# A mixer and a mixture of experts in one block, with four shared sets ahead of the routed tiles

**Trace summary.** The page is one execution under the profiler, slowest core; times in us unless marked ns, Lnnn a source line. Parts: engine busy times, 40 slices in busy tenths (PEclk is TensorE's granted clock), DMA queues, the critical chain, the costliest instruction groups (busy, mean ns, idle before and its releaser), DMA issues. The chain is left out here.

```text
span 765.2 us, 14086 instructions
## 1 busy us (share of the span) xinstructions
PE 682.7 (89%) x4102; PEld 584.7 (76%) x4102; DVE 560.0 (73%) x1147; ACT 405.8 (53%) x898; POOL 461.1 (60%) x800
## 2 busy tenths in 40 slices
PE   3668999999999998999998774996999999999597
PEld 2537778887788887887876553785999999997486
DVE  5346888878989789987788662785677777756864
ACT  4574576866767768577566322833443334433131
POOL 4313756747588887688885865634555566646800
PEclk9888999999999999999999986998999999999999
DMA  6100001121130221120300105653555444317631
GB/s 208 28 1 1 0 28 57 56 76 43 56 105 8 84 84 55 41 99 1 111 29 17 40 22 188 202 136 97 169 174 176 117 123 121 106 52 300 249 100 66
DMA packets 39737, 69.42 MB, mean 91 GB/s; under 512 B 5485, under 2 KB 29422, under 8 KB 39408
## 3 DMA queue, kind: packets, MB, share of 16 engines
q1 hardware_dynamic: 33184, 51.60, 20.4%
q0 software_dynamic: 6480, 16.92, 6.7%
HBM read 39.91 MB, written 29.51 MB: 91 GB/s over the span
## 5 line engine op out<-in xcount | busy, mean ns | idle before, releaser
L995 DVE SCALAR_TENSOR_TENSOR acc<-bank,vecs,acc 128x509 f32<-128x509 f32 x144 | 107.6, 748 | 12.1 <-ACT acc L889 7.9
L1864 POOL DMA_INDIRECT picked_outputs<-stage,dest x71 | 69.6, 980 | 65.2 <-DVE stage L1822 64.9
L368 POOL DMA_INDIRECT sorted_tokens<-xn,slot x64 | 67.7, 1058 | 19.2 <-issue 14.3
L803 PEld LDWEIGHTS bank<-xdt,mix 128*128 128x128 f32 x512 | 62.5, 192 | 15.9 <-issue 15.9
L1697 ACT ACTIVATE sv<-ebank 128x176 f32<-128x176 f32 x71 | 22.5, 317 | 90.4 <-PE ebank L1586 90.4
L818 PE MATMUL bank<-wo_n,yt 128*128 128x256 f32 x256 | 67.0, 409 | 1.4 <-ACT yt L903 1.4
L803 PE MATMUL bank<-xdt,mix 128*128 128x128 f32 (+1 forms) x512 | 60.8, 272 | 0.0
L818 PEld LDWEIGHTS bank<-wo_n,yt 128*128 128x128 f32 x256 | 50.8, 204 | 9.8 <-ACT yt L903 2.2
L1809 DVE TENSOR_TENSOR sv<-ebank,sv 128x176 f32<-128x176 f32 x71 | 24.3, 342 | 39.2 <-ACT sv L1697 39.2
L1178 POOL TENSOR_TENSOR y<-y,xd 128x512 f32<-128x512 f32 x32 | 40.8, 1274 | 18.7 <-DVE y L1037 18.2
L1163 POOL TENSOR_TENSOR xcd<-xdt,decay 128x512 f32<-128x512 f32 x32 | 35.8, 1119 | 24.7 <-PE bank L794 16.7
(11 more groups left out here) (275 smaller groups left out, 2284.4 us busy)
## 6 DMA issues: line engine op xcount, KB each, us to landing
stage<-sorted_tokens SPq DMA_DIRECT2D x71, 130.0 KB, 2.1
u_ln<-u_in SPq DMA_DIRECT2D x8, 512.0 KB, 4.1
u_res<-u_in SPq DMA_DIRECT2D x8, 512.0 KB, 4.4
wr_h<-picked_outputs SPq DMA_DIRECT2D x8, 512.0 KB, 13.5
x_between_phases<-x_kept SPq DMA_DIRECT2D x6, 512.0 KB, 3.0
normalised_between<-xt SPq DMA_DIRECT2D x6, 512.0 KB, 5.2
ws_raw<-normalised_between SPq DMA_DIRECT2D x6, 512.0 KB, 6.9
x_in<-x_between_phases SPq DMA_DIRECT2D x6, 512.0 KB, 10.7
```

What stands on the lines that cost most here:

```text
L368: G.indirect_dma_start(self.xs_d, bass.IndirectOffsetOnAxis(self.slot[:, j, at:at + 1], 0), self.xn[:, b, c, :], None).then_inc(self.scatt ...
L803: last = nc.tensor.matmul(bank[5][:, cols], mix[:, j % 2, h, :], xdt[:, j % 2, cols], start=True, stop=True)
L995: sig(V.scalar_tensor_tensor(acc[:, g, late:], bank[g][:, 0:TOK - late], vecs[:, tap:tap + 1], acc[:, g, late:], ALU.mult, ALU.add), conv_ ...
L1864: G.indirect_dma_start(y_d, bass.IndirectOffsetOnAxis(dest[:, t:t + 1], 0), yo[:, t % DEEP, :], None, bounds_check=2 * PICK - 1, oob_is_er ...
```

**Old kernel.**

| | before |
|---|---|
| time, median of 3 | 772.82 us (771.45 to 778.07) |
| profiled execution, own time | 766.93 us |
| profiled execution, span | 765.2 us |
| PE busy | 682.7 us (89%) |
| DVE busy | 560.0 us (73%) |
| POOL busy | 461.1 us (60%) |
| ACT busy | 405.8 us (53%) |
| mean granted clock of TensorE | 0.96 of full speed |

**Computes.**

```python
# u: (4, 1024, 256) float32
h = layernorm(u)
zxbcdt = h @ in_proj_w.T                       # z 512, x 512, B 128, C 128, dt 8
xBC = silu(causal_conv(xBC, 4 taps))
y = ssd(x, B, C, softplus(dt), A)              # state passed along each sequence
y = rms((y + D * x) * silu(z)) * norm_w
x1 = u + y @ out_proj_w.T
t = layernorm(x1)                              # 4096 tokens x 256
out = silu(t @ sw1) * (t @ sw3) @ sw2          # shared expert, all tokens, width 352
scores = softmax(t @ gate_w); weights, indices = top_k(scores, 2)
out += sum over the 2 picked of 8 experts: weight * (silu(t @ rw1[e]) * (t @ rw3[e]) @ rw2[e])   # width 176
return x1 + out
```

**Modification.** The two blocks become one: each engine goes from its last mixer piece straight to the second phase, behind waits for the last set's output `x1_ready` (PE also for the slots of the routing before the last). The operands that both phases split share one place (`wide_h`, `wide_l`, `xnt_h`, `xnt_l`), and the first split of the shared weights and the set of rows 6 move to the end of the mixer (H), with the constants of the tile tables. FRONT becomes a list for each engine, with pieces of the next set in it, and the last step of the mixer gets lists of its own (LAST). The lists of the steady steps stay as they are (BODY). EARLY goes from 3 to 4 shared sets ahead of the routed tiles. The second scatter of the last set reads a second copy of its rows, `xn_twin`, which ACT writes into free space of `stage`.

```diff
-        FRONT = "X0 L0 Z0 Z1 N0 Z2 Z3 D0 B0 I0 B1 I1 G0 V0 B2 I2 B3 I3 B4 I4 B5 I5 S0 E0 S1 C0 S2 S3"
+        FRONT = {
+            "PE": "X0 Z0 Z1 Z2 Z3 B0 B1 B2 B3 G0 B4 B5 E0 S0 S1 A0+ S2 Y0+ X0+ S3 Z0+ A1+",
+            "ACT": "X0 Z0 Z1 Z2 Z3 D0 B0 B1 B2 B3 G0 B4 N0 B5 E0 S0 C0 S1 A0+ S2 X0+ S3 Z0+ A1+ A2+",
+            "DVE": "X0 L0 D0 B0 B1 B2 N0 B3 G0 B4 B5 L0+ A0+",
+            "POOL": "B0 D0 L0 B1 V0 B2 I0 B0+ B3 I1 L0+ I2 I3 I4 A0+ B4 Y0+ A1+ W0+ Y1+ A2+ I5 B5",
+        }
...
+        LAST = {
+            "PE": "A2 Y1 T0 Y2 O0 M0 A3 T1 K0 O1 Y3 T2 O2 T3 O3 R1",
+            "ACT": "H0 T0 H1 H2 Q0 M0 O0 A3 T1 O1 T2 R0 H3 O2 T3 O3",
+            "DVE": "Y0 A1 A2 P0 Y1 T0 Q0 H0 Y2 T1 H1 A3 T2 K0 R0 H2 Y3 T3 R1 H3 R2",
+            "POOL": "P0 T0 Y2 W1 W2 Y3 A3 T1 T2 O0 W3 O1 O2 T3 O3 H0",
+        }
...
-            step(piece, FRONT, -1, 1, NS)
-            step(piece, " ".join(x for x in ORDER[name].split() if x.endswith("+")), -1, 1, NS)
-            for s in range(NS):
-                step(piece, ORDER[name], s // 2, s % 2, NS - 1 - s)
-        block = ctx.enter_context(nc.Block())
+            step(piece, FRONT[name], -1, 1, NS)
+            for s in range(NS - 1):
+                step(piece, BODY[name], s // 2, s % 2, NS - 1 - s)
+            step(piece, LAST[name], (NS - 1) // 2, 1, 0)
...
-        EARLY = 3
+        EARLY = 4
...
         GAP = {
-            "PE": "H00 H01 H02 D00 M K H10 H11 D01 R H12 D02 H20 N D10 H21 D11 H22 D12 D20 D21 D22",
-            "ACT": "X0 W0 S00 S01 W1 G00 S02 X1 Q M G01 G02 R W2 S10 S11 G10 X2 S12 W3 S20 G11 S21 G12 G20 "
-                   "S22 G21 W4 G22 X3",
-            "DVE": "X0 W0 G00 P G01 L00 G02 Q X1 W1 L01 K R0 L02 R1 G10 G11 L10 W2 X2 F0 R2 L11 G12 G20 T "
-                   "L12 L20 G21 W3 L21 F1 G22 W4 L22 X3 F2",
-            "POOL": "U51 U60 P C U61 U70 U71",
+            "PE": "H00 H01 D00 H02 H10 H11 D01 M H12 K D02 D10 H20 R H21 D11 D12 H22 D20 N D21 H30 H31 D22 "
+                   "H32 D30 D31 D32",
+            "ACT": "S00 S01 G00 W1 G01 W2 X1 S02 S10 Q M S11 G02 G10 X2 V G11 R S12 G12 S20 W3 S21 W4 G20 "
+                   "S22 X3 G21 S30 G22 G30 S31 S32 G31 X4 G32",
+            "DVE": "P G00 L00 G01 L01 X1 Q G02 W1 W2 G10 L02 K L10 G11 R0 X2 F0 R1 L11 G12 G20 L12 R2 F1 L20 "
+                   "G21 L21 X3 G22 T L22 W3 G30 F2 L30 G31 G32 L31 W4 L32 X4 F3",
+            "POOL": "U50 P U51 U60 U61 U70 V",
         }
...
-            load_weights(1)
-            load_weights(2)
             for par in range(2):
-                sp.wait_ge(x1_stored[par].handle, 16 * (NS // 2 - 1))
                 sp.wait_ge(r.xt_stored[par].handle, 16 * (NS // 2 - 1))
             conv_done(sp, 0)
             load_raw(1)
             load_raw(2)
+            need(sp, r.x1_ready, NS - 1, CH)
+            load_weights(1)
+            load_weights(2)
...
+            need(pe, r.x1_ready, NS - 1, CH)
+            need(pe, r.route, len(ROUTED) - 2, r.R_SLOT)
             play(GAP["PE"], pieces)
...
+            def scatter_twin():
+                last = NS - 1
+                need(pool, r.route, len(ROUTED) - 1, r.R_SLOT)
+                need(pool, twin_ready, 0, CH)
...
+                for c in range(CH):
+                    at = last * CH + c
+                    G.indirect_dma_start(xs_d, bass.IndirectOffsetOnAxis(r.slot[:, 1, at:at + 1], 0),
+                                         xn_twin[:, c // 2, c % 2, :], None).then_inc(r.scattered[last % 2].handle, 16)
```

More of the change, by code:

```diff
@@ L138, in __init__ @@
         self.ws_raw = sb("ws_raw", [P, 3, SB * DM])
+        self.wide_h = sb("wide_h", [P, KD, WIN], F32R)
+        self.wide_l = sb("wide_l", [P, KD, WIN], F32R)
+        self.xnt_h = sb("xnt_h", [P, KD, TOK], F32R)
+        self.xnt_l = sb("xnt_l", [P, KD, TOK], F32R)
+        self.sixteens = sb("sixteens", [P, E])
+        self.earlier = sb("earlier", [P, E, E])
+        self.tile_no = sb("tile_no", [P, 1])
+        self.tile_base = sb("tile_base", [P, E])
+        self.starts = sb("starts", [P, NS * CH])
+        self.iota_p = sb("iota_p", [P, 1], I32)
+        self.iota_s = sb("iota_s", [P, NS * CH], I32)
+        self.blank = sb("blank", [P, W])
         self.gate_w = sb("gate_w", [P, KD, E])
@@ L172, in __init__ @@
         self.x1_ready = sem("x1_ready", CH, ahead=True)
+        self.z_ps = sem("z_ps", 2 * CH)
+        self.b_ps = sem("b_ps", NB)
+        self.wh_ready = sem("e_wh_ready")
+        self.wl_ready = sem("e_wl_ready")
+        self.xth_ready = sem("xth_ready", KD)
+        self.xtl_ready = sem("xtl_ready", KD)
+        self.tile_consts = sem("tile_consts")
         self.gate_in = sem("gate_in")
@@ L176, in __init__ @@
         self.consts = sem("r_consts")
+        self.tile_step = sem("tile_step")
         self.stats_ready = sem("r_stats_ready", CH)
@@ L192, in __init__, with shared_weights, scalar_split, vector_split @@
         self.scattered = [sem(f"scattered{k}") for k in range(2)]
+    def shared_weights(self, k):
+        at = slice(k * SB * DM, (k + 1) * SB * DM)
+        return flat(self.wide_h[:, :, :])[:, at], flat(self.wide_l[:, :, :])[:, at], self.ws_raw[:, k, :]
+    def scalar_split(self, act, j):
+        A = self.nc.scalar.activation
+        need(act, self.z_ps, self.NS - 1, 2 * CH)
+        need(act, self.b_ps, self.NS - 1, NB)
+        if j < 3:
+            if j == 0:
+                act.wait_ge(self.raw_in.handle, 48)
+            hi, _, src = self.shared_weights(j)
+            sig(A(hi, src, ACT.Copy), self.wh_ready)
+        else:
+            need(act, self.xt_ready, self.NS - 2, KD)
+            for k in range(KD):
+                sig(A(self.xnt_h[:, k, :], self.xt[:, 0, k, :], ACT.Copy), self.xth_ready)
+    def vector_split(self, dve, j):
+        V = self.nc.vector
+        if j < 3:
+            hi, lo, src = self.shared_weights(j)
+            dve.wait_ge(self.wh_ready.handle, j + 1)
+            sig(V.tensor_tensor(lo, src, hi.bitcast(F32), ALU.subtract), self.wl_ready)
+        else:
+            for k in range(KD):
+                need(dve, self.xth_ready, 0, k + 1)
+                sig(V.tensor_tensor(self.xnt_l[:, k, :], self.xt[:, 0, k, :], self.xnt_h[:, k, :].bitcast(F32),
+                                    ALU.subtract), self.xtl_ready)
     def tensor_piece(self, pe, kind, m, banks, small, wait_x, wait_small):
@@ L397, in constants, with tile_constants, step, settled @@
         pool.sem_inc(self.consts.handle, 1)
-def mixer(nc, NS, u_v, win, wo, vec, w1, w3, w2, x1_d, x1_stored, r):
+    def tile_constants(self, pool):
+        G, base = self.nc.gpsimd, self.base
+        made = [0]
+        def step(ins):
+            ins.then_inc(self.tile_step.handle, 1)
+            made[0] += 1
+        def settled():
+            pool.wait_ge(self.tile_step.handle, made[0])
+        step(G.memset(self.blank[:, :], 0.0))
+        step(G.memset(self.earlier[:, :, :], 1.0))
+        for e in range(E):
+            step(G.memset(self.sixteens[:, e:e + 1], float(e * FE // RB)))
+        step(G.iota(self.iota_p[:, :], [[0, 1]], 0, channel_multiplier=1))
+        step(G.iota(self.iota_s[:, :], [[P, self.NS * CH]], 0, channel_multiplier=0))
+        settled()
+        step(G.affine_select(out=self.earlier[:, :, :], in_=self.earlier[:, :, :], compare_op=ALU.is_gt, fill=0.0,
+                             base=0, pattern=[[1, E], [-1, E]], channel_multiplier=0))
+        step(G.tensor_copy(self.tile_no[:, :], self.iota_p[:, :]))
+        step(G.tensor_copy(self.starts[:, :], self.iota_s[:, :]))
+        settled()
+        step(G.tensor_scalar(self.tile_base[:, :], self.tile_no[:, 0:1].to_broadcast([P, E]), float(P), None,
+                             ALU.mult))
+        step(G.tensor_scalar(self.blank[:, DM:DM + 1], self.tile_no[:, :], float(2 * self.PICK), None, ALU.add))
+        settled()
+        step(G.tensor_tensor(self.tile_base[:, :], self.tile_base[:, :], base[:, :], ALU.add))
+        settled()
+        pool.sem_inc(self.tile_consts.handle, 2)
+def mixer(nc, NS, u_v, win, wo, vec, w1, w3, w2, x1_d, x1_stored, r, block):
     ctx = ExitStack()
@@ L411, in mixer @@
         ident, neg_half, x1, x1_ready = r.ident, r.neg_half, r.x1, r.x1_ready
-        win_h = sb("win_h", [P, KD, WIN], F32R)
-        win_l = sb("win_l", [P, KD, WIN], F32R)
+        win_h, win_l, xnt_h, xnt_l, z_ps, b_ps = r.wide_h, r.wide_l, r.xnt_h, r.xnt_l, r.z_ps, r.b_ps
         wo_n = sb("wo_n", [P, KI, DM])
@@ L432, in mixer @@
         xn = sb("xn", [P, CH, DM])
-        xnt_h = sb("xnt_h", [P, KD, TOK], F32R)
-        xnt_l = sb("xnt_l", [P, KD, TOK], F32R)
         sz = sb("sz", [P, 2, CH, DI])
@@ L511, in mixer @@
         xntl_ready = sem("xntl_ready", KD)
-        z_ps = sem("z_ps", 2 * CH)
         dt_copied = sem("dt_copied", CH)
         z_ready = sem("z_ready", 2 * CH)
-        b_ps = sem("b_ps", NB)
         acc_ready = sem("acc_ready", NB)
@@ L560, in mixer @@
         res_loaded = [sem("res_loaded0"), sem("res_loaded1")]
```

(93 more changed lines are left out.)

**Effect.** The edit saved 3.6% of the run time.

| | before | after |
|---|---|---|
| time, median of 4 | 773.21 us (771.45 to 778.07) | 746.57 us (740.50 to 747.52) |
| ratio after / before, 95% interval | | 0.9643 (0.9584 to 0.9702) |
| profiled execution, own time | 766.93 us | 747.52 us |
| profiled execution, span | 765.2 us | 745.8 us |

The medians differ by 26.6 us and the two spans by 19.4 us. The traces can place only the 19.4 us; the rest is taken up in the part that begins with Why.

The account below looks back on a forecast made before the run. PE was taken as the bound, busy 682.7 of 765.2 us, so only its idle time could be won. The terms 12 + 4 + 4 - 2 = 18 us put the median of 772.8 at about 755 us, range 743 to 769.

Parts of the forecast that it names:

- The handover, 12 us won of 14: Between mixer and second phase: PE's waits of 4.00 us for routing and 10.09 us at the block boundary shrink, winning 12 us.
- Moving a set from the end to the stretch ahead of the tiles is neutral: Fourth shared set moved ahead of the routed tiles: costs the same PE time there, about 12.6 us, so no net change.
- The stretch up to the tiles, 4 us of waits filled: Before the routed tiles: earlier routing and second row copy remove the 3.45 us wait, small waits may fill; 4 us won.
- The tail loses 2 us: At the kernel's end: one set less covers loads and additions of the picked outputs, so 2 us lost.
- The start, 4 us: At the kernel's start: convolution matmuls moved ahead fill the 5.95 us wait for a_f; 4 us won, as VectorE limits too.
- The slower end, routed weights loaded too late: About 782 us: late routed weights hold up shared sets 15 us, shorter tail waits another 10 us; chance of slower 0.10.

**Why the forecast of a gain was right, and too small.**

The forecast was 755 us from 772.8, a gain of 18 us made of four terms; the time fell to 746.6 us, by 26.6 us. The main cause is idle time of TensorE (PE): in the two traces it fell from 82.5 to 64.3 us, 18.2 of the 19.4 us between their spans. At the handover between the two phases, from the first chunk of the last set to the first shared matmul, 10.2 us of idle time went away, ahead of that 4.7 us, and behind the routed tiles 4.0 us. The stretch between the first shared matmul and the first tile idled 8.9 us before and after, but holds a set more now; without that set about half to two thirds of the gain would have been lost again: with three sets in the new order the kernel took 759.1 us, and with three sets in the old order 764.7 us.

- **The handover, 12 us won of 14: right.** From the first chunk of the last set it was 11.9 us in the traces, 10.2 us of idle time and 1.7 us of faster matmuls, at a mean granted clock of 0.93 and not 0.85; the forecast had no term for the clock. Three edits share the gain. With a block boundary put back the kernel took 751.1 us; with the boundary and the split of the shared weights behind it, 759.4 us; with the routing of set 6 ahead of the last chunk again, 750.8 us, and PE's wait of 4.00 us returned exactly.
- **Moving a set from the end to the stretch ahead of the tiles is neutral: this step failed.** It counted a set as the same 12.6 us of PE in either place, which holds only where PE is the limit. Ahead of the tiles it was not: the last routing, its scatters and the padding rows are a chain of their own. With three sets in the new order, the tiles started 62.5 us after the first shared matmul, and with four 67.4 us, so the fourth set cost 4.9 us there and not 12.6: it added 11.8 us of busy time and took away 6.9 us of idle time, nearly all of it the 6.6 us that PE had waited for the first tile. At the end it gave back 17.0 us (77.03 to 60.06), 3.3 us of them idle time, for which the set and the new lists of the end were not told apart. Together that is worth 12.1 us, and the timed kernels differ by 12.5 us. What the set would be worth behind the late handover of the kernel before was not run.
- **The stretch up to the tiles, 4 us of waits filled: this step failed too.** The wait for the first tile fell from 3.45 to 0.72 us, but over the stretch PE idles 8.9 us before and after. The stretch is 1.9 us shorter than the kernel before would give (56.76 plus 12.6, less 67.44), and that is matmul time, at a granted clock of 0.95 and not 0.91. The idle time stayed because the handover had moved: the old lists, reached 13 us earlier, stood 10.7 us at the transposes of the last routing in the run with three sets in the old order, waiting for the scatters of set 5. The second copy of the rows was credited with a part of this. It was not tried alone; in the trace of after, the last scatter's issue ends at 512.9 us and the first tile's load waits until 524.2 us, and follows the last weight split. So it can hardly have been on the path of the four sets.
- **The tail loses 2 us: wrong in sign.** Beyond the moved set the rest got 4.2 us shorter, 4.0 us of it idle time. PE still stands behind DVE, which adds the picked outputs, but for 3.7 us and not 5.5.
- **The start, 4 us: right in idle time, under-sized in the timed runs.** Up to the last set's first chunk PE idled 4.7 us less than before. The trace shows a lead of 3.3 us at the second step of the mixer and of 1.7 us later, 1.5 us having gone to one wait for the routing arithmetic between 192 and 208 us. With the old start list back the kernel took 753.7 us, 7.2 us more. The profile of before shows a fast start: at the same matmul on `st` it was 4.8 us ahead of the profiled execution of the kernel with the old list back, which was granted a lower clock there. That goes with the gap between 3.3 and 7.2 us; with one trace of each kernel the cause is not shown.
- **The slower end, routed weights loaded too late: not borne out.** With one block they cost PE 2.2 us, at the second set. With two blocks that wait grew to 5.2 us, so the mechanism exists. The terms named for it, 15 and 10 us on 755, give 780 us and not 782.

At the handover the parts add up: measured from the last chunk, boundary and split cost 8.9 us when undone and the last step 4.2 us, 13.1 of 13.4 us. Over the kernel they do not. Undone one at a time they cost 12.8 us (boundary and split), 4.3 us (last step), 12.5 us (fourth set) and 7.2 us (start), 36.8 us together, and the whole change won 26.6 us. This fits an early handover and a fourth set that need each other, but no run has the fourth set with the late handover and the lists of before, so that is not shown.

The page of before also understated the time to be won. Its profiled execution took 766.9 us at a mean granted clock of 0.960; 13 later executions of the same kernel took 768.4 to 777.4 us at 0.945 to 0.958. The kernel after took 740.5 to 747.5 us at 0.967 to 0.984. So 19.4 us of the 26.6 us are in the two traces by name. The other 7.2 us are a difference between executions: the slower ones have the lower mean clock, but in which stretch they lost the time, and whether the clock or longer waits came first, is not shown.

**What to carry to other kernels.**

Before calling a moved piece of work neutral, ask what sets the end of the stretch that it moves into: where that is a chain of small waits (routing, scatter, padding rows), work of the busy engine fills idle time and costs less than its own length there, 4.9 us for 12.6 us here. When one wait is taken out, look at what the engine reaches next and who frees its buffer: the lists that suited the late start stood 10.7 us at the next hand-over. When a wait goes away, compare the granted clock of the stretch as well as its idle time. And price a gain from more than the one profiled execution when the granted clock moves between executions.

**What the runs showed of the hardware.**

The granted clock was low in stretches with long waits, 0.85 at the handover of before with 20.4 us idle of 58.2, but idle time alone does not give it: with the same start list it was 0.71 in one window of 20 us with 7.5 us idle, and 0.81 in the same window of another kernel's execution with 8.8 us idle. At the lower of its two levels, 1.2 GHz, matmuls of 512 columns follow each other in 0.43 us, at 2.4 GHz in 0.23 us. The kernel after shows both behind its wait of 2.63 us, in the timeline of PE:

```profile
459.56 0.39 PE L99 MATMUL ebank<-xnt_h,wide_h 128*128 128x512 f32 x1
459.79 0.39 PE L97 MATMUL ebank<-xnt_h,wide_l 128*128 128x512 f32 x1
...
461.09 0.63 PE L98 MATMUL ebank<-xnt_l,wide_h 128*128 128x512 f32 x1
461.52 0.63 PE L99 MATMUL ebank<-xnt_h,wide_h 128*128 128x512 f32 x1
```

The slow matmuls come behind the first five, not at once. Eight of them follow each other at 0.41 to 0.43 us, from 460.25 us to 463.65 us, about 0.2 us each above the fast spacing: an estimate of 1.6 us on top of the wait itself. The Trainium skill says in "TensorE: Matmul & The Clock Gate", Part 1, that the clock has only these two levels and follows the recent activity of TensorE; the spacings here agree.

The end of an indirect DMA on POOL in the profile is not the landing of its rows: the last scatter of set 5 ended at 475.79 us in the run with three sets and the lists of before, and the engine that waited for it went on at 480.58 us. The Trainium skill says the same in "Perfetto Trace Analysis", section "DMA Instruction — SWDGE (GPSIMD)", where the profiled end is the end of writing descriptors; this trace agrees, with 4.8 us between the two.
